# A graph kernel's edge sort and block build, from windows of 128 destination nodes to halves of 64

### What is the reference?

```python
edge_index = jnp.stack([src, dst])
h = jnp.maximum(_layernorm(x, axis=-1), 0.0)
x = x + _L0_gnn_ref(h, edge_index, ...)       # two rounds of messages with attention
h = jnp.maximum(_layernorm(x, axis=-1), 0.0)
x = x + _L1_gnn_ref(h, edge_weight, src, dst, ...)
h = jnp.maximum(_layernorm(x, axis=-1), 0.0)
x = x + _L2_gnn_ref(h, edge_index, edge_attr_4, ...)
h = jnp.maximum(_layernorm(x, axis=-1), 0.0)
x = x + _L3_gnn_ref(h, edge_index, edge_type_16, ...)

# in layer 1, both ways round
m = ft[src] * w[:, None]
msum = jax.ops.segment_sum(m, dst, num_segments=n_nodes)
# in layer 2, four times
etypes = jnp.argmax(edge_feat, axis=1)
trans = jnp.einsum('nd,tod->tno', h, W_edge) + b_edge[:, None, :]
msg = trans[etypes, src]
a = jax.ops.segment_sum(msg, dst, num_segments=N)
h = _gru_cell(a, h, W_ih, W_hh, b_ih, b_hh)
```

### What was edited?

The unit of the sort becomes half a window, 64 destination nodes (`HN`), of which there are 49 (`HALVES`), each with at most 19 tiles (`JH`) and one tile of 128 slots in every bin. `route` counts edges by halves. In the sort the five words of an edge are multiplied with the one-hot in one instruction, and the layout of `edge_words` changes for it. In `build_blocks` a bin is two halves with 64 destination columns each; the halves' products are written side by side and no longer added, the weights multiply `down` (the destinations' one-hot) and not `left`, and ScalarE copies two bins in one instruction where it can.

```diff
+HN = P // 2
+HALVES = -(-N // HN)
+JH = 19
+SLOT = P
-SLOT = 2 * P
@@ route: counts
-            for w in range(NW):
+            for w in range(HALVES):
                 ...
                 eng.tensor_scalar(in_win[:, w % 3, :], win16[:, :], float(w), None, ALU.is_equal).then_inc(s_in, 1)
 ...
-                eng.matmul(bank, all_one[:, :], in_win[:, w % 3, 0:LT // 2], start=True, stop=False)
-                eng.matmul(bank, all_one[:, :], in_win[:, w % 3, LT // 2:LT], start=False, stop=True).then_inc(s_half, 1)
+                for q in range(4):
+                    last = eng.matmul(ps[:, SUMS + w % 2, 0:LT // 4], all_one[:, :], in_win[:, w % 3, q * LT // 4:(q + 1) * LT // 4],
+                                      start=q == 0, stop=q == 3)
+                last.then_inc(s_half, 1)
 ...
+            c.step(eng.tensor_tensor_scan(half_end[:, :], k.ones[:, 0:2 * NW], of_half, 0.0, ALU.mult, ALU.add))
+            ...
+            c.step(eng.scalar_tensor_tensor(k.fit[:, :], col[:, :], float(JH), k.fit[:, :], ALU.is_le, ALU.mult))
@@ sort_bins
+    J = JH
     F = NS * J
-                for a in range(WORDS):
-                    eng.tensor_tensor(in_pairs(word[:, w % 3, :, a, :]), in_pairs(hot[:, w % 3, :, :]),
-                                      words[:, a, bass.ds(first, J), :].unsqueeze(2).to_broadcast([P, J, NS // 2, 2]),
-                                      ALU.mult).then_inc(s_word, 1)
+                each = [P, J, WORDS, NS // 2, 2]
+                eng.tensor_tensor(word[:, w % 3, :, :, :].rearrange("p j a (r two) -> p j a r two", two=2),
+                                  in_pairs(hot[:, w % 3, :, :]).unsqueeze(2).to_broadcast(each),
+                                  words[:, bass.ds(first, J), :, :].unsqueeze(3).to_broadcast(each), ALU.mult).then_inc(s_word, 1)
 ...
-                for ch in range(CHUNKS):
-                    ...
-                    eng.tensor_tensor(in_pairs(place[:, n % 3, :, :]), every(slot_no, CH),
-                                      rank16[:, ch * CH:(ch + 1) * CH, :].unsqueeze(2).to_broadcast([P, CH, SLOT // 2, 2]),
-                                      ALU.is_equal).then_inc(s_place, 1)
+                eng.tensor_tensor(in_pairs(place[:, w % 3, :, :]), every(slot_no, J),
+                                  rank16[:, :, :].unsqueeze(2).to_broadcast([P, J, SLOT // 2, 2]), ALU.is_equal).then_inc(s_place, 1)
@@ build_blocks
+    UNITS = ((0, 1), (2, 3), (4,))
-                eng.tensor_tensor(in_pairs(right[:, b, :, :]), every(pair_no, S), of(pair_of, T4 * P), ALU.is_equal).then_inc(s_hot, 1)
-                eng.tensor_tensor(in_pairs(down[:, b, :, :]), every(lane_no, S), of(dst_of, P), ALU.is_equal).then_inc(s_hot, 1)
-                eng.wait_ge(s_hot, g * 6 + 1)
-                for j in range(3):
-                    eng.tensor_tensor(in_pairs(heavy[:, b, j, :, :]), in_pairs(left[:, b, :, :]), of(part_of[:, j, :, :], P),
-                                      ALU.mult).then_inc(s_hot, 1)
+                eng.tensor_tensor(in_pairs(right[:, b, :, :]), every(pair_no, S), of(pair_of, T4 * HN), ALU.is_equal).then_inc(s_hot, 1)
+                eng.tensor_tensor(in_pairs(down[:, b, :, :]), every(lane_no[:, 0:HN], S), of(dst_of, HN), ALU.is_equal).then_inc(s_hot, 1)
+                eng.wait_ge(s_hot, g * 4 + 3)
+                each = [P, S, 3, HN // 2, 2]
+                eng.tensor_tensor(heavy[:, b, :, :, :].rearrange("p e j (r two) -> p e j r two", two=2),
+                                  in_pairs(down[:, b, :, :]).unsqueeze(2).to_broadcast(each),
+                                  part_of[:, at:at + S, :, :].unsqueeze(3).to_broadcast(each), ALU.mult).then_inc(s_hot, 1)
 ...
-                for i in range(G):
-                    n = g * G + i
-                    if n >= CNT:
-                        eng.wait_ge(s_ev, n - CNT + 1)
-                    for half in range(2):
-                        e = 2 * i + half
-                        last = eng.matmul(k.ps[:, n % CNT, :], left[:, b, e, :], right[:, b, e, :], start=half == 0, stop=half == 1)
+                for u, unit in enumerate(UNITS):
+                    n = g * len(UNITS) + u
+                    if n >= 2:
+                        eng.wait_ge(s_ev, n - 1)
+                    for i in unit:
+                        for half in range(2):
+                            e = 2 * i + half
+                            last = eng.matmul(k.ps[:, n % 2 * 2 + i - unit[0], half * T4 * HN:(half + 1) * T4 * HN], left[:, b, e, :],
+                                              right[:, b, e, :], start=True, stop=True)
                     last.then_inc(s_mm, 1)
 ...
                         for j in range(3):
-                            last = eng.matmul(psf[:, AHEAD * BANK + i * P:AHEAD * BANK + (i + 1) * P], heavy[:, b, j, e, :],
-                                              down[:, b, e, :], start=half == 0 and j == 0, stop=half == 1 and j == 2)
+                            last = eng.matmul(psf[:, to:to + HN], left[:, b, e, :], heavy[:, b, e, j, :], start=j == 0, stop=j == 2)
 ...
-                    eng.activation(piece[:, g % PIECES, :, i * P:(i + 1) * P],
-                                   k.ps[:, n % CNT, :].rearrange("p (t c) -> p t c", t=T4), ACT.Copy).then_inc(s_ev, 1)
+                    eng.activation(piece[:, g % PIECES, :, unit[0] * P:(unit[0] + size) * P].rearrange("p t (e c) -> p t e c", c=HN),
+                                   psf[:, n % 2 * 2 * BANK:(n % 2 * 2 + size) * BANK].rearrange("p (e t c) -> p t e c", t=T4, c=HN),
+                                   ACT.Copy).then_inc(s_ev, 1)
```

More of the change, by code:

```diff
@@ L149, in route @@
     k.edges = ExitStack()
-    k.words = k.sb("edge_words", [P, WORDS, LT + J, 2], BF16, k.edges)
+    k.words = k.sb("edge_words", [P, LT + J, WORDS, 2], BF16, k.edges)
     k.bins = k.sb("edge_bin", [P, LT + J], F16, k.edges)
@@ L178, in route @@
         win16, in_win = sb("win16", [P, LT], BF16), sb("in_win", [P, 3, LT], BF16)
-        all_one, halves = sb("all_one", [P, P], BF16), sb("halves", [P, 2, LT // 2])
-        counts = sb("counts", [P, NW])
+        all_one, quarter = sb("all_one", [P, P], BF16), sb("quarter", [P, 2, LT // 4])
+        counts, in_half = sb("counts", [P, NW]), sb("in_half", [P, NW, 2])
+        half_end, half_span = sb("half_end", [P, 2 * NW]), sb("half_span", [P, 2, 2 * NW])
+        half_i = sb("half_i", [P, 2, 2 * NW], I32)
+        of_half = in_half[:, :, :].rearrange("p w h -> p (w h)")
         listed = k.listed = nc.dram_tensor("listed", [P, D_WORDS, LT], F32, kind="Internal").ap()
@@ L188, in route @@
         ps = k.ps
-        PREF, CNT, END, WIN, HALF = 7, 1, 3, 4, 6
+        PREF, CNT, END, WIN, SUMS = 7, 1, 3, 4, 6
         NCH = LT // (2 * SC)
@@ L234, in window_starts @@
             eng.sem_inc(s_tot, 1)
+            eng.wait_ge(s_left, 1)
             eng.wait_ge(s_sums, 1)
-            eng.wait_ge(s_count, NW)
+            eng.wait_ge(s_count, HALVES)
+            c.step(eng.tensor_tensor(counts[:, :], in_half[:, :, 0], in_half[:, :, 1], ALU.add))
             c.step(eng.tensor_scalar(flag[:, :], ps[:, CNT, NW:NW + 1], 0.0, None, ALU.is_equal))
@@ L259, in window_starts @@
             c.step(eng.scalar_tensor_tensor(tiles[:, :], spans[:, :], k.fit[:, 0:1], tiles[:, :], ALU.mult, ALU.add))
+            first, last = 0, 1
+            c.step(eng.tensor_tensor_scan(half_end[:, :], k.ones[:, 0:2 * NW], of_half, 0.0, ALU.mult, ALU.add))
+            c.step(eng.tensor_tensor(half_i[:, first, :], half_end[:, :], of_half, ALU.subtract))
+            c.step(eng.tensor_scalar(half_i[:, last, :], half_end[:, :], float(P - 1), None, ALU.add))
+            c.step(eng.tensor_scalar(half_i[:, :, :], half_i[:, :, :], 7, None, ALU.arith_shift_right))
+            c.step(eng.tensor_copy(half_span[:, :, :], half_i[:, :, :]))
+            c.step(eng.tensor_copy(k.first_half[0:1, :], half_i[0:1, first, :]))
+            c.step(eng.tensor_tensor(half_span[:, last, :], half_span[:, last, :], half_span[:, first, :], ALU.subtract))
+            c.step(eng.scalar_tensor_tensor(half_span[:, last, :], of_half, 0.0, half_span[:, last, :], ALU.is_gt, ALU.mult))
+            c.step(eng.tensor_reduce(col[:, :], half_span[:, last, :], AX.X, ALU.max))
+            c.step(eng.scalar_tensor_tensor(k.fit[:, :], col[:, :], float(JH), k.fit[:, :], ALU.is_le, ALU.mult))
             c.step(eng.tensor_tensor_scan(ends[:, :], k.ones[:, 0:NW], tiles[:, :], 0.0, ALU.mult, ALU.add))
@@ L362, in _ @@
                 eng.activation(of(D_SRC), raw["src"][:, :], ACT.Copy).then_inc(s_cast, 1)
-                for w in range(NW):
+                for w in range(HALVES):
                     eng.wait_ge(s_half, w + 1)
-                    eng.activation(halves[:, w % 2, :], ps[:, (HALF, HALF + 1)[w % 2], 0:LT // 2], ACT.Copy,
-                                   accum_out=counts[:, w:w + 1]).then_inc(s_count, 1)
```

(89 more changed lines are left out.)

42 lines of the change are left out of this document (22 added, 20 removed).

### Where does the old version spend its time?

How to read it: one execution, slowest core, us unless ns; L and a number is a source line. 1 busy time by engine, 2 the same in 40 slices (tenths; PEclk the granted TensorE clock), 3 DMA queues, 4 the chain that set the end, 5 groups by cost and what they waited for, 6 DMA issues and landing times. The chain is left out here.

```text
span 7123.4 us, 102137 instructions
## 1 busy us (share of the span) xinstructions
PE 5712.8 (80%) x31681; PEld 3974.8 (56%) x31789; DVE 3453.7 (48%) x7423; ACT 1813.7 (25%) x4557; POOL 2367.6 (33%) x2470
## 2 busy tenths in 40 slices
PE   3667777677777877777789899999999998777776
PEld 2544444477777667777644444444444444667666
DVE  6999999566666566666666321212112114111111
ACT  2026666344444344444310200101001003000000
POOL 0000000277777377777600000000000000677775
PEclk7889999899999999999989899999999999555555
DMA  1015555444444344444456255454554553222222
GB/s 56 1 70 206 207 205 205 148 127 128 128 128 128 81 132 128 128 128 128 115 210 251 106 193 181 144 193 143 185 190 136 192 184 128 68 53 53 52 53 49
DMA packets 418909, 951.13 MB, mean 134 GB/s; under 512 B 61905, under 2 KB 274310, under 8 KB 408582
## 3 DMA queue, kind: packets, MB, share of 16 engines
q1 hardware_dynamic: 314502, 681.10, 28.2%
q0 software_dynamic: 104192, 267.02, 14.4%
HBM read 741.69 MB, written 206.20 MB: 133 GB/s over the span
## 5 line engine op out<-in xcount | busy, mean ns | idle before, releaser
L1640 POOL DMA_INDIRECT ring<-rows,stage x1632 | 1594.0, 977 | 1466.6 <-ACT stage L1686 970.1
L1530 POOL DMA_INDIRECT ring<-rows,stage x808 | 764.0, 945 | 2773.3 <-ACT stage L1514 2527.5
L1241 PE MATMUL ps<-strip,trans_part 128*128 128x512 f16 (+1 forms) x8400 | 1649.4, 357 | 22.7 <-DVE trans_part L1172 22.7
L1711 PE MATMUL ps<-here,spread 128*128 x3264 | 973.6, 423 | 459.9 <-DVE spread L1651 253.2
L1241 PEld LDWEIGHTS ps<-strip,trans_part 128*128 128x128 bf16 x8400 | 781.5, 98 | 943.8 <-issue 75.8
L1711 PEld LDWEIGHTS ps<-here,spread 128*128 128x128 f32 x3264 | 584.8, 199 | 574.3 <-issue 524.3
L1670 DVE TENSOR_TENSOR ring<-ring,ps 128x512 f32<-128x512 f32 x816 | 560.4, 687 | 672.3 <-PE ps L1711 647.6
L1568 PE MATMUL ps<-ring,mark 128*128 128x128 f32 x1616 | 627.5, 492 | 290.2 <-DMA ring<-rows,stage 290.2
L1729 PE MATMUL ps<-ring,mark 128*128 128x128 f32 x3264 | 711.7, 306 | 0.1
L1168 DVE TENSOR_TENSOR trans<-ps,be 128x512 f32<-128x512 f32 x100 | 69.2, 692 | 1253.0 <-PE ps L1233 1253.0
L1729 PEld LDWEIGHTS ps<-ring,mark 128*128 128x128 f32 x3264 | 588.0, 201 | 49.4 <-issue 0.2
(11 more groups left out here) (302 smaller groups left out, 6197.8 us busy)
## 6 DMA issues: line engine op xcount, KB each, us to landing
strip<-adj SPq DMA_DIRECT2D x400, 800.0 KB, 4.3
adj<-piece SPq DMA_DIRECT2D x125, 640.0 KB, 3.1
locs<-loc_rows SPq DMA_DIRECT2D x420, 128.0 KB, 3.1
ahead<-ahead_piece SPq DMA_DIRECT2D x125, 320.0 KB, 2.1
back<-back_piece SPq DMA_DIRECT2D x125, 320.0 KB, 2.4
sheet<-ahead SPq DMA_DIRECT2D x25, 1600.0 KB, 8.8
sheet<-back SPq DMA_DIRECT2D x25, 1600.0 KB, 7.4
ring<-rows,stage POOLq DMA_INDIRECT x2440
```

Source lines behind the costliest of these rows:

```text
L1241: last = eng.matmul(k.ps[:, b, 0:cols], part[:, (step * NW + w) % TABLES, m, t * D:(t + 1) * D], strip[:, at % RING, c0:c0 + cols], start= ...
L1530: eng.indirect_dma_start(ring[:, t, :], None, rows, bass.IndirectOffsetOnAxis(stage[:, t:t + 1], 0)).then_inc(s_full[q], 16)
L1640: eng.indirect_dma_start(ring[:, t, :], None, rows, bass.IndirectOffsetOnAxis(stage[:, t:t + 1], 0)).then_inc(s_full[q], 16)
L1711: last = eng.matmul(hid[:, j, :], spread[:, q, t * P:(t + 1) * P], here[:, bass.ds(cols[t] * 2, W2)], start=True, stop=True)
```

### What were the times without the change?

| | us |
|---|---|
| median of three runs | 7175.91 |
| profiled execution, its own time | 7125.13 |
| its span | 7123.4 |
| PE busy | 5712.8 (80%) |
| PEld busy | 3974.8 (56%) |
| DVE busy | 3453.7 (48%) |
| ACT busy | 1813.7 (25%) |
| POOL busy | 2367.6 (33%) |

### What was expected?

VectorE, busy 799.07 of 800 us in the block build, bounded it before; afterwards the handshake of ScalarE and TensorE would. 7176 - 245 (build) - 23 (sort) + 22 (counts) gives 6930 us, range 6860 to 7025.

### Did it help?

Faster: a run takes 3.7% less time than it did.

The changed kernel takes 6904.08 us (median of ten runs, 6884.85 to 6923.32); before, ten runs have their median at 7177.74 us (7133.38 to 7202.92). The ratio is 0.9627, 95% interval 0.9606 to 0.9648, so the kernel is 3.7% faster, by 274 us. The forecast was 6930 us, 6860 to 7025.

A forecast was written before the change was run, and what follows sets the result against it.

The forecast's parts named there:

- The limit moves to the handshake of ScalarE and TensorE, with the transfers close behind: Block build: after the change ScalarE and TensorE waiting on each other limit a group, put at 4.45 us, transfers next.
- the 3.9 us that the prediction gave each of them: Block build: VectorE's narrower instructions sum to 3.9 us a group after the change, as much as ScalarE has.
- A group at 4.45 us, 245 us saved: Block build: a group falls from 6.4 to 4.45 us, so 125 x 1.95 saves 245 us.
- The sort takes 6.1 us a half, 23 us less in all: Sort: 49 halves at about 6.1 us, 299 us, replace 25 windows at 12.9 us, 322 us; 23 us less.
- The counts cost 22 us more: Edge counts: 25 at a pitch of 0.62 us become 49 at about 0.72, with small steps behind; 22 us more.
- The layers after it keep their time: Layers after the build: they read the same matrices, so their time does not change.
- The rival of a slower end, the general path: Whole build: over 19 tiles a half or 128 slots a bin forces it, well above 10000 us; unlikely, any slower end 0.02.
- the other, that the instructions with more dimensions run at half the pace: VectorE's instructions with more dimensions: half pace returns about 200 us, time near 7130 us; no chance of its own given.

### Why the prediction came close, and which steps missed

The main cause of the gain is VectorE's smaller work in the block build. Before the change it was busy 799 of 800 us there, 6.41 us for each of 125 groups; with halves of 64 nodes the comparison for `right` has 2,560 elements for 5,120 (1.48 us for 2.81), and the products with the weights 1,920 in one instruction for 3,840 in three (1.16 us for 2.28). A group takes 4.00 us and the stage 296 us less. With the wide comparison put back alone the kernel took 7037 us, with the weights back on the source side alone 7004, against 6904 with the change, and the terms add up to 6.43 us a group (3.78 of VectorE's work now, 1.33, 1.00, and 0.32 for `down` at half its width) against 6.41 measured before. That the narrower matmuls and the larger copies were needed as well, to get down to 4.00, is likely but was not run: TensorE was busy 599.77 of 800 us before, and if its old work could not be packed closer, a group would take at least 4.8 us, by estimate from that figure.

The Trainium skill ("VectorE: DVE Perf Modes", the section on mode 2x_1P) gives two results a cycle for 16-bit tensors with elements side by side, which at the clock of 0.96 GHz in the same page's Specifications is an estimated 0.52 ns an element. The trace agrees, with 0.52 ns an element between 1,280 and 5,120 elements, and the instructions with one more dimension kept that pace (1,920 elements in 1.158 us, 2,470 in 1.440).

Point by point:

- "The limit moves to the handshake of ScalarE and TensorE, with the transfers close behind." Right as to the two engines. What limits a group is a ring through both: the matmuls of the third unit (the fifth bin of the group), the 30 matmuls for `ahead`, the transposes of the group before, ScalarE's `back` copy and its first `piece` copy, which frees the bank for the next third unit; 4.01 us from start to start. With two thirds of the product with the weights left out, VectorE has 0.67 us less in a group, and a group still takes 4.00 us. With the transposes moved to where TensorE waits anyway, which takes them out of the ring, a group takes 3.81 us on average. VectorE and ScalarE are close behind the ring, as the 3.9 us that the prediction gave each of them has it: at first a group then takes 3.73 us, with VectorE busy 118.89 of 120 us and ScalarE 118.69, and only later does ScalarE wait for transfers, 18.7 of 440 us, at 340 GB/s.
- "A group at 4.45 us, 245 us saved." This term was mis-sized by 51 us: the stage saved 296. I had ScalarE waiting between its `piece` and `ahead` copies; it waits nothing there (0.1 us in all of 480), because the 30 matmuls with 64 columns take 1.04 us a group, 35 ns each, for the 1.85 us that 30 with 128 columns took in the line below, from the kernel before. Its only wait in a group is 0.33 us ahead of the `back` copy. With 4.00 us in place of 4.45 the term would have been 125 x 2.41 = 301.

```profile
801.70 1.85 PE L820 MATMUL ps<-down,heavy 128*128 128x128 bf16 x30 [0.61 <-DVE heavy L788]
```

- "The sort takes 6.1 us a half, 23 us less in all." It takes 6.40 us, and sort and decoding together lose 12 us. The sum of the instructions held, but each pass has a wait of 0.50 us, from the count of full bins to the next pass's first instruction, that does not shrink with the pass: 12.4 us in 25 windows before, 24.9 us in 49 halves. The kernel waits for that count there and then loads the number of the next pass's first tile into a register; which of the two takes the time was not tried. A part that is done twice as often has its fixed waits twice as often. One instruction for the five words is worth 12.5 us: with them multiplied in five again, sort and decoding took 352.0 us for 339.5, so halves alone would have left the sort where it was (351.4 us before).
- "The counts cost 22 us more." 15.6 us, at 0.56 us a half in place of 0.72.
- "The layers after it keep their time." Layers 1 to 3 did, within 1.4 us. Layer 0 did not: 2381 us for 2309 in the profiled executions. Two profiles of the kernel before have 2309 us, and five of the changed kernel's variants, with the very same code in this layer, have 2362, 2383, 2387, 2397 and 2401. The time is in GpSimd's gathers: 255 of 1,632 take more than 1.1 us after the change and 96 before, and of these 247 and 76 begin while VectorE compares two operands in SBUF (the next but one section). In the medians the loss comes to about 18 us, if the other stages kept the times of their profiles: the stages ahead of layer 0 gained 292 us by the traces, the medians 274. The timed runs of before have their median 53 us above both profiled executions; since the other stages repeat within 2 us, I put those 53 us to layer 0 as well, but no timed run has a trace, so that isn't shown.
- The rival of a slower end, the general path, did not come: the stages after the sort are where they should be. Nor did the other, that the instructions with more dimensions run at half the pace. Its price of 200 us was high by the prediction's own terms: 1.0 us more in the product puts VectorE at 4.9 us a group, 0.45 over the forecast limit of 4.45, which is 56 us, and 1.3 us more in the words of each of 49 halves is some 63.

So the right total owes something to misses that cancel: the build gave 51 us more than forecast, the counts 6 more, the sort 11 less, and layer 0 took about 18 back; that leaves 28, for 26 between forecast and result. That they cancel is luck.

### What carries over to other kernels?

Where one engine is busy for 799 of 800 us in a stage, its gain is the sum of its own instructions, down to the next limit, so size that limit with the widths of after the change: here a ring through two other engines, each only partly busy. Look for it in the timeline, instruction by instruction, from one start to the same start a round later; what stands outside the ring can be shortened at no gain, and reordering one link (the transposes, to where their engine waits) took 16 us off the stage. Then measure the whole: that kernel's time stayed at 6904 us, since a later layer with the same code took 16 us more. When passes are halved and doubled in number, count the fixed waits of a pass apart from its elements.

### What did the runs show of the hardware?

**Gathers of GpSimd and comparisons of VectorE.** Of the 72 us of layer 0, 65 are in GpSimd's own instructions. Its 1,632 gathers have 1593.98 us busy in the layer before and 1658.82 after, at the same median (947 ns) and the same wait of 0.30 us between them. After the change there are stretches in which about one in four takes 1.35 to 1.45 us. The timeline of the changed kernel shows what these have in common, with `mark` a comparison of two operands in SBUF:

```profile
1321.98 0.67 DVE L1686 TENSOR_TENSOR mark<-tile_no,by_dst 128x512 f32<-128x512 f32 x1
...
1322.11 1.35 POOL L1664 DMA_INDIRECT ring<-rows,stage  x1 [0.30 <-issue]
...
1327.46 0.69 DVE L1686 TENSOR_TENSOR mark<-tile_no,by_dst 128x512 f32<-128x512 f32 x1
1327.52 1.44 POOL L1664 DMA_INDIRECT ring<-rows,stage  x1 [0.30 <-issue]
1329.15 0.69 DVE L1694 TENSOR_TENSOR ring<-ring,ps 128x512 f32<-128x512 f32 x1 [1.01 <-DMA ring<-rows,stage]
```

A gather that starts while `mark` runs ends about 0.8 us after `mark` does (1322.65 to 1323.46, 1328.15 to 1328.96), nearly as if it had only then begun, and VectorE then waits for its data (1.01 us in the last line). At this place of the kernel before, `mark` began well after one gather did and ended as the next one began, and cost nothing:

```profile
1703.55 0.99 POOL L1640 DMA_INDIRECT ring<-rows,stage  x1 [0.30 <-issue]
...
1704.23 0.69 DVE L1662 TENSOR_TENSOR mark<-tile_no,by_dst 128x512 f32<-128x512 f32 x1
1704.85 0.95 POOL L1640 DMA_INDIRECT ring<-rows,stage  x1 [0.30 <-issue]
```

The Trainium skill ("SBUF — State Buffer", the section on SBUF's two separate sides) tells of a pair of ports that VectorE and GpSimd share under an exclusive lock, taken by a VectorE instruction in a two-port mode or, against a GpSimd operation that reads SBUF, by one with two SBUF inputs; the loser waits for the whole instruction. The trace agrees with that in these two places.

It agrees over the whole layer too. Before the change 96 gathers take more than 1.1 us, and 76 of them start while `mark` runs; after it 247 of 255 do, and all of these end 0.81 to 0.84 us after `mark`. VectorE's addition `ring<-ring,ps` is as long (0.69 us) but has one input in PSUM: 493 gathers of the changed kernel start with over 0.1 us of it to go, and one of them is long. What the long gathers take beyond 947 ns adds up to 38 us before and 108 us after, which is 70 of the 72 us; layer 0 less this sum is 2262 to 2274 us in all eight profiles, while layer 0 itself goes from 2309 to 2401. No run moved `mark` or the gathers, so this rests on the traces alone.

The loss depends on how the two engines' rhythms fall against each other, and that differs between kernels with the same code here. What sets the rhythm, an earlier stage's end or something else, was not tried and stays open.

**Transfers.** The 1.31 MB of a group (328 GB/s over 4.00 us) went out at 207 GB/s before (share 0.58), at 207 GB/s before (share 0.58), at 328 after (1.00), and 340 with the transposes moved out of the ring (1.03), where ScalarE began to wait for them. The Trainium skill ("DMA: Bandwidth & Descriptors", Specifications) puts the limit of one core's share of HBM at about 358 GB/s; the highest rate that a steady stretch of the block build shows in these runs is 341, over 120 us, so none reaches that figure. The share for a group's bytes was not constant: 3.7 us before (0.58 x 6.41), 3.9 to 4.0 us in the changed kernel and in the four variants whose groups take 3.8 to 5.1 us, so a share of 1.00 was reached sooner than scaling the old one foretold (3.72 of 4.00, 0.93), and at 1.00 no engine waited for a transfer in the stage yet. Why a group's bytes take a larger share after the change was not found.
